# A mixer whose large products stand around every level, with two of five input additions moved from POOL to DVE

### Which function is being tuned?

```python
x_last = jnp.concatenate([jnp.zeros_like(x[:, :1]), x[:, :-1]], axis=1)
b_a = x_last - x
xx = x + b_a * miu_x
h = jnp.tanh(xx @ A).reshape(5, B * T, 32)
miu = jnp.einsum('smk,skc->smc', h, Bp).reshape(5, B, T, C) + lam
x5 = x[None] + b_a[None] * miu
w_in, k_in, v_in, r_in, g_in = (x5[0], x5[1], x5[2], x5[3], x5[4])
w = td_miu + jnp.tanh(w_in @ tdA) @ tdB
k = k_in @ Wk.T * jnp.exp(jnp.minimum(w, 0.0))
v = v_in @ Wv.T
r = r_in @ Wr.T
g = jnp.tanh(g_in @ Wg1) @ Wg2
y = wkv6(r, k, v, w, u)        # S <- S * exp(w_t) + k_t v_t, y_t = r_t (S + u k_t v_t), per head of 64
yn = per_head_norm(y) * gamma + beta
out = yn * g @ Wo.T
...
x = x + ga * out               # then layernorm, modulation, RMS norm, router, experts
```

### Which lines change?

On every engine the jobs of a mixer step are put in another order. On PE, the products of W and K come first, and between any two levels there is a projection or another large product; the gate's product G2 goes behind G1. On DVE, the additions for W and K (`add_own`) follow their blends; the other jobs follow PE's new order. On POOL only V, R and G are added; b_a of the next sequence and WoG (one sequence ahead) are made late in the step before, and the addition of h2 is split in four. The high half of the tanh products is loaded once instead of twice, and ACT copies it to the other 64 partitions. The sync engine holds back two loads until levels 2 and 8 are made. The order of the PSUM banks of the levels follows.

```diff
-        lv = Banks(ctx, nc, 3, 3, [... "lv16_", "r32_", "G2", "r64_", "KT" ... "KV", "Y0", "Y1"], "lv",
-                   [0, 1, 2, 0, 1, 2, 0, 1, 2, 0, 1, 2, 0, 1, 2, 1, 0, 1, 2])
+        lv = Banks(ctx, nc, 3, 3, [... "lv16_", "r32_", "r64_", "G2", "KT" ... "KV", "Y0", "Y1"], "lv")
...
@@ sync
-                for k in range(2):
-                    sp.dma_start(hs[2 * LR * k:2 * LR * (k + 1), :, :], src).then_inc(H_in.sem, 16)
+                sp.dma_start(hs[0:2 * LR, :, :], src).then_inc(H_in.sem, 16)
...
+                    if mid:
+                        lv.wait_filled(sp, mid, "lv2_1")
                     need(sp, x5_done, nxt, back=2)
...
+                    lv.wait_filled(sp, mid, "lv8_1")
                     tl.wait_drained(sp, mid, "WO1", back=2)
...
@@ tensor, in miu: need(pe, H_in, row) becomes need(pe, twice_done, row); in step:
+                if cur:
+                    miu(cur, S_W)
+                if cur:
+                    miu(cur, S_K)
                 if fin:
                     need(pe, tok_done, fin)
...
-                if cur:
-                    miu(cur, S_W)
                 if old:
-
                     lv.wait_drained(pe, old, "Y1")
...
-                if mid:
-                    need(pe, upd_done, mid, 1)
-                    diagonal(mid, "lv2_")
                 if fin:
                     tl.wait_drained(pe, after(fin), "XT1")
...
-                if cur:
-                    miu(cur, S_K)
-                if mid:
-                    need(pe, upd_done, mid, 2)
-                    diagonal(mid, "lv4_")
+                if mid:
+                    need(pe, upd_done, mid, 1)
+                    diagonal(mid, "lv2_")
                 if cur:
                     need(pe, x5_done, cur, 2)
                     project_narrow(cur, "tdA", tdA, S_W, 0)
                     miu(cur, S_V)
-                if mid:
-                    need(pe, upd_done, mid, 3)
-                    diagonal(mid, "lv8_")
...
+                if mid:
+                    need(pe, upd_done, mid, 2)
+                    diagonal(mid, "lv4_")
+                if cur:
                     need(pe, x5_done, cur, 4)
                     for c in range(CT):
                         project(cur, f"K{c}", Wk, S_K, c * P, (c + 1) * P)
-                if mid:
-                    need(pe, upd_done, mid, 4)
-                    diagonal(mid, "lv16_")
+                if mid:
+                    need(pe, upd_done, mid, 3)
+                    diagonal(mid, "lv8_")
...
+                if mid:
+                    need(pe, upd_done, mid, 4)
+                    diagonal(mid, "lv16_")
+                if cur:
+                    miu(cur, S_G)
+                if cur:
+                    need(pe, x5_done, cur, 8)
+                    for c in range(CT):
+                        project(cur, f"R{c}", Wr, S_R, c * P, (c + 1) * P)
                 if mid:
                     need(pe, upd_done, mid, 5)
...
(behind r32, the product with WoG, r64 and G1, the block of G2 that stood ahead of the R projection)
...
@@ vector
+            def add_own(row, s):
+
+                slot = X5_SLOT[s]
+                pj.wait_filled(dve, row, {0: "R1", 1: "G1b"}[s], back=1)
+                for c in range(CT):
+                    pj.wait_drained(dve, row, f"miu{s}{c}")
+                    nc.vector.tensor_tensor(x5[:, slot, c, :], tt[:, (2 * s + c) % T_RING, :], hp[:, row.odd, c, 1:T + 1],
+                                            ALU.add).then_inc(x5_done.sem, 1)
...
                 if cur:
+                    need_dma(dve, h_in, cur)
                     blend(cur, S_W)
-                if mid:
-                    lv.wait_filled(dve, mid, "lv2_1")
-                    double(mid, 2)
-                    merge(mid, "lv2_", 2)
+                    add_own(cur, S_W)
                 if cur:
                     blend(cur, S_K)
+                    add_own(cur, S_K)
...
(then: softmax, level 2, blend V, level 4, the norm's reciprocal, KG, blend R, level 8, gn, level 16, blend G, r32, ...)
...
-                if cur:
-
-                    pj.wait_filled(dve, cur, "lv1_1")
-                    double(cur, 1)
-                    need(dve, acc_zero, cur)
-                    merge(cur, "lv1_", 1)
-
                 if old:
                     need(dve, ms_done, old)
                     nc.vector.tensor_scalar(msr[:, :], ms[:, :], 1.0 / C, RMS_EPS, ALU.mult, ALU.add)\
                       .then_inc(msr_done.sem, 1)
-                if mid:
-
+                if cur:
+                    pj.wait_filled(dve, cur, "lv1_1")
+                    double(cur, 1)
+                if mid:
                     lv.wait_filled(dve, mid, "KV")
...
+                if cur:
+                    need(dve, acc_zero, cur)
+                    merge(cur, "lv1_", 1)
                 if old:
                     need(dve, rr_done, old)
...
@@ gpsimd
-                    need_dma(pool, h_in, cur)
-
-                    pj.wait_drained(pool, cur, "miu41", back=1)
-                    for c in range(CT):
-                        last = nc.gpsimd.tensor_tensor(ba[:, c, :], hp[:, cur.odd, c, 0:T], hp[:, cur.odd, c, 1:T + 1],
-                                                       ALU.subtract)
-                    last.then_inc(ba_done.sem, 1)
...
-                if cur:
-                    add(cur, S_W)
-                    add(cur, S_K)
+                if cur:
+                    need(pool, x5_done, cur, 4)
...
                     add(cur, S_V)
                     add(cur, S_R)
+                if cur:
+                    add(cur, S_G)
                 if old:
                     need(pool, var_done, old)
                     nc.gpsimd.tensor_tensor(rstd[:, :], var[:, :], half[:, :], ALU.pow).then_inc(rstd_done.sem, 1)
...
(then ba of nxt, h2 in four pieces, WoG of mid, rr)
...
@@ scalar
+                if nxt:
+                    need(act, H_in, nxt)
+                    nc.scalar.activation(hs[2 * LR:P, :, :].bitcast(F32R), hs[0:2 * LR, :, :], ACT.Copy)\
+                      .then_inc(twice_done.sem, 1)
```

More of the change, by code:

```diff
@@ L606, in mixer @@
                    [0, 1, 2, 0, 1, 2, 0, 1, 2, 0, 1, 2, 0, 1, 2, 1, 2, 0, 1, 2, 0, 1, 2])
-        lv = Banks(ctx, nc, 3, 3, [f"{job}{o}" for job in ("lv2_", "lv4_", "lv8_", "lv16_", "r32_", "G2", "r64_",
-                                                           "KT") for o in range(2)] + ["KV", "Y0", "Y1"], "lv",
-                   [0, 1, 2, 0, 1, 2, 0, 1, 2, 0, 1, 2, 0, 1, 2, 1, 0, 1, 2])
+        lv = Banks(ctx, nc, 3, 3, [f"{job}{o}" for job in ("lv2_", "lv4_", "lv8_", "lv16_", "r32_", "r64_", "G2",
+                                                           "KT") for o in range(2)] + ["KV", "Y0", "Y1"], "lv")
         tl = Banks(ctx, nc, 6, 2, ["XT0", "XT1", "SS", "LG", "RB0", "RB1", "WO0", "WO1"], "tl")
@@ L618, in mixer @@
         h_in = [sig(f"mx_h_in{k}") for k in range(2)]
-        H_in = sig("mx_H_in", 2, 16)
+        H_in, twice_done = sig("mx_H_in", 1, 16), sig("twice_done")
         x_in = [sig(f"mx_x_in{k}", 2) for k in range(2)]
@@ L672, in step @@
                 if mid:
+                    lv.wait_filled(sp, mid, "lv8_1")
                     tl.wait_drained(sp, mid, "WO1", back=2)
+                    settle(sp, keep)
                     sp.dma_start(x[:, mid.odd, :, :], ins["x"][mid.n].rearrange("(c p) d -> p c d", p=P))\
@@ L714, in miu @@
                 if s == 0:
-                    need(pe, H_in, row)
+                    need(pe, twice_done, row)
                 for c in range(CT):
@@ L880, in step @@
                         tl.fill(last, f"WO{j}")
-                if cur:
-                    miu(cur, S_G)
-                if mid:
-                    pj.wait_drained(pe, mid, "G1b")
-                    for g in range(2):
-                        lv.wait_free(pe, mid, f"G2{g}")
-                    for c in range(CT):
[L888 to L900, removed]
-                if cur:
-                    need(pe, x5_done, cur, 8)
-                    for c in range(CT):
-                        project(cur, f"R{c}", Wr, S_R, c * P, (c + 1) * P)
                 if mid:
@@ L925, in step @@
                     project_narrow(cur, "G1b", Wg1, S_G, P)
+                if mid:
+                    pj.wait_drained(pe, mid, "G1b")
+                    for g in range(2):
+                        lv.wait_free(pe, mid, f"G2{g}")
+                    for c in range(CT):
+                        for g in range(2):
+                            nc.tensor.matmul(lv.tile(f"G2{g}")[:, c * (T // 2):(c + 1) * (T // 2)], Wg2[:, c * P:(c + 1) * P],
+                                             tg[:, mid.odd, g * (T // 2):(g + 1) * (T // 2)], start=(c == 0), stop=False,
+                                             skip_group_check=True)
+                    last = [None, None]
+                    for c in range(CT):
+                        for g in range(2):
```

(76 more changed lines are left out.)

8 lines of the change are left out of this document (2 added, 6 removed).

### What did one profiled run look like?

One profiled execution on the slowest core, in us unless ns is written; L12 is line 12 of the kernel. 1 busy time (PEld: TensorE's weight loads), 2 busy tenths in 40 slices (PEclk: granted clock), 3 DMA queues, 4 the chain that ended last, 5 costly groups with the idle time before them and its releaser, 6 DMA issues. The chain is left out here.

```text
span 3279.3 us, 88789 instructions
## 1 busy us (share of the span) xinstructions
PE 2515.6 (77%) x36484; PEld 1881.5 (57%) x36484; DVE 2281.7 (70%) x4343; ACT 1064.2 (32%) x2085; POOL 1322.7 (40%) x1009
## 2 busy tenths in 40 slices
PE   5564588888888888888887888861139999999998
PEld 2221255555555555555555555551139888898887
DVE  5444467777777777677777767657946878778785
ACT  4453143434334343434434343430011212212121
POOL 3555233333433333343434333311005565655655
PEclk8877699999899989989889998975569999999999
DMA  5777432323223232323223232213074453544443
GB/s 155 217 215 211 115 92 64 105 58 99 70 80 89 64 105 64 105 58 93 76 72 97 64 105 58 70 47 56 0 80 97 104 116 87 123 100 106 106 94 53
DMA packets 232546, 309.15 MB, mean 94 GB/s; under 512 B 50992, under 2 KB 170752, under 8 KB 230048
## 3 DMA queue, kind: packets, MB, share of 16 engines
q1 hardware_dynamic: 203552, 252.71, 28.6%
q0 software_dynamic: 28672, 51.46, 8.0%
HBM read 186.48 MB, written 107.15 MB: 90 GB/s over the span
## 5 line engine op out<-in xcount | busy, mean ns | idle before, releaser
L1237 POOL TENSOR_TENSOR x<-tt,hpm 128x512 f32<-128x512 f32 x320 | 382.7, 1217 | 597.7 <-DVE tt L1020 575.7
L1885 ACT ACTIVATE logits<-xb,b 128x512 f32<-128x512 f32 x256 | 168.0, 687 | 632.8 <-PE xb L1742 502.5
L1058 DVE TENSOR_TENSOR KG<-KG,full 128x512 f32<-128x512 f32 x192 | 168.8, 879 | 200.7 <-PE lv L755 102.1
L1759 PE MATMUL xb<-w_high,h_high 128*128 128x256 f32 x1024 | 292.2, 285 | 0.0
L1759 PE MATMUL xb<-w_high,h_low 128*128 128x256 f32 x1024 | 289.7, 283 | 0.0
L1759 PE MATMUL xb<-w_low,h_high 128*128 128x256 f32 x1024 | 289.7, 283 | 0.0
L1020 DVE SCALAR_TENSOR_TENSOR tt<-pj,col,bam 128x512 f32<-128x512 f32 x320 | 224.8, 743 | 82.3 <-PE pj L718 74.9
L131 POOL TENSOR_TENSOR w_low<-w,w_high 128x2048 fp32r<-128x2048 f32 x32 | 155.3, 4853 | 270.9 <-DVE w_high L127 259.4
L755 PEld LDWEIGHTS lv<-RF,KG 64*32 64x32 f32 x16384 | 163.3, 114 | 163.4 <-issue 162.9
L755 PE MATMUL lv<-RF,KG 64*32 64x32 f32 x16384 | 181.3, 212 | 90.2 <-DVE accm L1046 50.8
L1920 POOL DMA_INDIRECT out_dram<-out_rows,token x128 | 214.1, 1673 | 62.9 <-issue 37.2
(11 more groups left out here) (242 smaller groups left out, 5886.7 us busy)
## 6 DMA issues: line engine op xcount, KB each, us to landing
hs<-scratch_loT SPq DMA_DIRECT2D x64, 640.0 KB, 8.1
scratch_table<-tbl SPq DMA_DIRECT2D x32, 544.0 KB, 3.3
x<-in_x_dram SPq DMA_DIRECT2D x32, 512.0 KB, 5.1
scratch_hT<-hp SPq DMA_DIRECT2D x32, 512.0 KB, 5.8
hpm<-scratch_hT SPq DMA_DIRECT2D x32, 512.0 KB, 6.2
xm_in<-in_x_dram SPq DMA_DIRECT2D x32, 512.0 KB, 6.8
mb<-scratch_mod SPq DMA_DIRECT2D x32, 512.0 KB, 4.4
scratch_table<-mb SPq DMA_DIRECT2D x32, 512.0 KB, 5.3
```

Source lines behind the costliest of these rows:

```text
L1058: nc.vector.tensor_tensor(K4[:, :, 0, :], K4[:, :, 0, :], f2[:, :, 1:2].to_broadcast([P, n, L]), ALU.mult)
L1237: nc.gpsimd.tensor_tensor(x5[:, slot, c, :], tt[:, (2 * s + c) % T_RING, :], hp[:, row.odd, c, 1:T + 1], ALU.add).then_inc(x5_done.sem, 1)
L1759: last = nc.tensor.matmul(xb.tile(f"Y{j}")[:, (k % 2) * C:(k % 2 + 1) * C], h[:, f, k * P:(k + 1) * P].bitcast(F32R), w[:, f, :].bitcast(F ...
L1885: xb.drain(nc.scalar.activation(h_raw[:, f // 2 % 2, f % 2, :], xb.tile(f"H{g}{f}")[:, 0:TB], ACT.Gelu, bias=b1[:, mid.odd, f:f + 1]), f"H ...
```

### How long did it take before?

| | |
|---|---|
| time, median of 3 runs | 3292.12 us (3286.14 to 3299.06) |
| profiled execution | 3281.14 us, span 3279.3 us |
| PE busy, share of the span | 2515.6 us, 77% |
| DVE | 2281.7 us, 70% |
| POOL | 1322.7 us, 40% |
| ACT | 1064.2 us, 32% |
| granted TensorE clock, mean | 0.881 |

### What was expected?

The prediction took a chain between PE and DVE to set the mixer step; its terms summed to -3.2 us a step, -102 us over 32 steps. It expected 3190 us, 3115 to 3280, with 0.82 for faster by over 0.5%.

### Faster or slower?

Change in run time: +2.2%.

The changed kernel takes 3365.86 us, median of 4 runs (3350.98 to 3376.03), against 3294.8 us before (median of 4, the three runs of the table above and one more): a ratio of 1.0216 with a 95% interval of 1.0171 to 1.026. It is slower, by some 71 us; the forecast was 3190 us.

The account below looks back on a forecast made before the run.

Parts of the forecast that it names:

- the sum: Mixer step: 2.75 - 2.5 - 1.55 - 1.6 - 2.3 + 2.0 = -3.2 us, over 32 steps -102 us.
- a chain that goes back and forth between PE and DVE: Mixer: claimed to set the step, no engine being full, so DVE's waits are counted, not its busy time.
- the prediction's 58.5: Mixer step in us before the change, from 16 steps in 936 us.
- The additions, plus 2.75 us a step: DVE: four added 128x512 additions from SBUF at 0.69 us each, 2.75 us more a step.
- The products of tbl (the normed tokens), minus 2.3 us: Four tbl products, 1.1 us each, fall to 0.4 to 0.5 once POOL's bam and WoG move ahead.
- The first blend's wait, minus 2.5 us: DVE's wait for the first blend's product goes, as PE makes W and K products ahead of the transposes.
- The levels' wait, minus 1.55 us: About half of the 3.1 us small levels wait for PE goes; DVE has work while PE projects.
- The first doubling's wait, minus 1.6 us: About half of DVE's 3.2 us wait before the doubling that follows the first level goes.
- What comes back, plus 2.0 us: New waits per step: transposes about 1.3 us, late r64 and gate copy about 0.7 us.
- the wait of the first products for a bank: Transposes wait for four products, one needing a bank the first blend frees: about 1.3 us a step.
- a late r64: r64 and the copy of the gate come late in the step: about 0.7 us together.
- The rival that was named: DVE's waits merely move, 2.75 us of additions stand alone: +88 us, 3380 us; chance of slower 0.11.

### Why was the prediction wrong?

**The outcome's main cause is the place of the levels 2 to 16 among the large products.** With the R projection and its copies put back the kernel took 3369.4 us, no less than the changed kernel's 3365.9; with the levels 2 to 16 and the first products of the step put back as well, on PE and on DVE, it took 3278.3 us, 91 us less, although the additions on DVE and all the rest of the change stayed. The additions back on POOL in the new order gave 3356.0 us, so the loss is not theirs.

**How the sum was made.** The prediction took a chain that goes back and forth between PE and DVE, and added up what DVE would wait less and work more: minus 3.2 us a step, where plus 2.3 was measured. (A step of the kernel before took 57.1 us; the prediction's 58.5, from 16 steps in a stretch that holds 16.4, changes nothing in this.) The chain exists, but each engine takes its jobs in a fixed order, so a wait that is removed on one engine is a saving only if the other engine gets on sooner. In the changed kernel DVE's largest new wait, 4.6 us a step, is for msr, the mean square of the RMS norm, which the new order puts ahead of the doubling that follows the first level. With msr put back behind that doubling this wait was gone, and the time only went from 3365.9 to 3352.8 us, within the intervals of both. The step can be counted on PE as well: idle for 10.3 us before and 10.4 after, busy for 46.8 and then 49.0; the 2.34 us of difference times 32 steps are the 71 us. That idle and busy time add up to the step is so on every engine, and does not show by itself which one bounds it.

**The additions, plus 2.75 us a step.** Right in size: 41.0 us in 16 steps, 2.56 each. They were nearly free in the new order: without them DVE waited 55.3 us in 16 steps for the router's logits in place of 18.2.

**The products of tbl (the normed tokens), minus 2.3 us, as POOL would no longer work beside them.** Right: 1120 ns each before, 478 after, minus 2.58 us a step, once POOL's b_a and WoG no longer ran beside them. The Trainium skill's page SBUF — State Buffer, section Who interferes with whom, says that a DVE instruction with two SBUF inputs contends with a GpSimd instruction that reads SBUF; these rows agree. This gain and the cost of the additions cancel.

**The first blend's wait, minus 2.5 us.** Half of it came: 40.5 us for all blends in 16 steps before, 18.8 after. PE now makes the products of W and K ahead of the transposes, but they start 1.4 us late on average, and every second step this is a gap of some 2.5 us behind the loop's branch, at a place where the kernel before waits for tbl in any case.

**The levels' wait, minus 1.55 us.** This step failed, and with it the sum. The prediction saw that DVE has work while PE runs a projection, and not that a level, which holds up every later level, now stands behind more work on PE: the product of K and the logits too ahead of level 2, and tdA, V's product and tdB (the two products of the decay and, between them, that of V) ahead of level 4. Level 2 starts 2.75 us later in the step than before and level 4 4.8 us later, though the doubling that level 4 needs has ended 2.9 us ahead of it. DVE's wait for these levels grew from 49.6 to 55.5 us in the same stretch, 3.0 to 3.5 us a step; with the levels put back it was 27.6 us.

**The first doubling's wait, minus 1.6 us.** It went altogether, 3.2 us a step, but the wait of 4.6 us for msr took its place, which the sum had at nothing.

**What comes back, plus 2.0 us.** Too small, and in part the wrong way. The prediction named the wait of the first products for a bank, and a late r64. But r64, the largest span, started 1.1 us earlier in the step than before (43.1 for 44.2), and DVE's wait for it went (47.9 us); one of 49.9 us for r32 came, since PE now makes the R projection ahead of r32. The prediction named neither this wait nor those of the second decay product (tdB) and of the R projection for banks that late blends empty (1.1 us a step each), nor that PE's products would themselves last longer. Moving the products and blends of V and G ahead took the two bank waits down to 0.5 and 0.2 us, and the time to 3348.3 us, ratio 1.0169 in place of 1.0216: a minor part.

**The longer products.** PE's busy time rose by 2.2 us a step. Of this the R projection has 1.0 (3.63 to 4.64 us) and the products of the inputs 1.4 (3.08 to 4.45, with waits for banks inside), each counted without what overlaps the job before it. In one step of the changed kernel, read on the timeline, PE stood idle for 1.1 us ahead of level 16 and 2.7 us within it, and the granted clock from there to the end of the R projection, which took 4.95 us, is 0.71 of 2.4 GHz, so it was at 1.2 GHz for part of it; in the kernel with the levels back PE came to the same projection busy, the clock was 1.00 there, and it took 3.60 us. The total time at 1.2 GHz does not tell the kernels apart: 10.1 us a step before, 12.7 after the change, but 10.6 both with R alone put back, which was as slow as the changed kernel, and with the levels back too, which was not. What differs is where it falls. In the two slow kernels a large product behind the late levels has a part of it, and is longer by 1.1 us a step (the R projection, changed kernel) or 1.5 us (the product with WoG, R put back); in the kernel before and the one with the levels back both of these ran at 2.4 GHz in all of 20 steps. So about half of the loss (1.1 of 2.3 us a step in the changed kernel) shows as large products at 1.2 GHz. No run changed the clock alone.

**The rival that was named** came nearest: waits that merely move while the additions are paid in full, 3380 us. Its price was the additions', and it is the order that costs; that the sizes agree is chance.

**What stays open.** Which of the four levels' places costs most was not separated, nor the place of the products of W and K, which the same edit put back. Between the kernel with R alone put back and that with the levels back the step differs by 2.65 us, 2.0 of it in PE's idle time and 0.6 in its busy time; how much of either is due to waits for the chain and how much to gaps without a cause in the profile was not tested. The levels put back with R left ahead of r32 was not tried, so a part may belong to both together. The rest of the change is not a loss: with it, and the levels and R as before, the kernel is 0.4% faster than before (interval 0.2 to 0.5%).

### What carries over to other kernels?

Where two engines with fixed orders hand a serial chain to and fro, the links of the chain belong, by this case, as early in each queue as they can start; filling the gap with large work only pays if that work ends before the link is ready. Count such a change by when each link starts, on both engines, and not by adding up the waits of one of them. Look, too, at what stands behind a wait of PE: here a large projection there ran in part at 1.2 GHz, and was 1.1 to 1.5 us longer for it. An order is to be moved on all engines that share its banks: the R projection moved on PE alone made ACT wait 15.3 us and cost 95 us.

### What did the runs show of the hardware?

PE has gaps inside a level, between two matmuls that wait for nothing in the profile (2.68 us ahead of the last two of a level 16). Of the 24 such gaps over 1 us in 20 steps of the changed kernel, 20 have an instruction load (a packet of 16,384 or 8,192 bytes; the trace does not say for which engine) that starts between 1 us before them and their end; at 11 packets a step of 59 us, chance would give some 12. In the kernel before it is 20 of 21 gaps, and with the levels back 17 of 17. The mean gap is 2.1 us in the changed kernel. No run isolated this. The kernel before has 2.1 us of such gaps a step, the changed one 2.5 and the one with the levels back 1.7, so their sum does not explain the loss, but their place may have a part in it. In the changed kernel such a gap falls within level 16 in every second step (2.5 to 2.7 us), right ahead of the products of G and R. In the kernel before and the one with the levels back it falls within level 2 or 4 in most of the steps that alternate with ones without a gap, and there PE hardly waits for DVE ahead of level 8, as it does for some 2 us in the others. The Trainium skill's page Runtime: NRT & Kernel Launch, section Instruction fetch mechanics, says that an engine refills its instructions in blocks of 16 KiB of 256 instructions, mostly hidden, and that a taken branch can force a fetch that stalls it. The larger packets have the size of these blocks; if the gaps are such fetches, they are not hidden in a level of 128 weight loads and 128 matmuls made in 1.3 us.

Behind the branch of the loop, on PE's sequencer, the first matmul of the next two steps started 3.6 to 4.2 us later in all 8 turns of the kernel before, of the changed one and of the one with the levels back. Each time an instruction packet starts 0.9 to 1.6 us behind the branch.

What the lower clock costs depends on what stands behind the wait: the R projection went from 3.60 to 4.8 us with 2.2 us of it at 1.2 GHz, the product with WoG from 3.72 to 5.2 us with 3.1 us of it, once that stood there instead.
